# A mixture-of-experts tail: the last pair's products added as rows onto the transposed output sum, two output tiles on ScalarE

### What is the reference?

```python
# x: 448 tokens x 256; 64 experts, 6 per token, at most CAP = 48 rows per expert
buf[e, slot] = x[tok]                        # rows sent to their experts
h = silu(buf @ w_gate) * (buf @ w_up)        # 96 wide, per expert
o = h @ w_down                               # 256 wide, per expert
y = segment_sum(o[e, slot] * weight, tok)    # rows back to their tokens
shared = (silu(x @ ws_gate) * (x @ ws_up)) @ ws_down
out = layernorm(x + y + shared)
layernorm(v) = (v - mean(v)) / sqrt(var(v) + 1e-5)   # over the 256 channels
```

### What was edited?

The combination of pair 30 becomes the last that goes into the transposed sum, so `y_filled` is raised there. The down products of pair 31 come after it. The three groups of `stay_warm` matmuls go. Pair 31 is not combined into the transposed sum: after the eight transposes, its high and low rows are multiplied by `dispT` (tokens as columns of the stationary operand) and accumulate in banks 0 and 1 onto the transposed-back sum, two matmuls of 256 columns per tile. Each bank has its own signal for its add. ACT copies its half of the sum before pair 31's high part, and DVE before the low part. The last outputs of tiles 2 and 3 are made on ACT as `rstd * v + shift`, with `shift = -mean * rstd` from one more DVE instruction; tiles 0 and 1 stay on DVE.

```diff
--- before.py
+++ after.py
@@ -250,6 +250,7 @@
         ve = sb("ve", [P, NT], F32)
         sd = sb("sd", [P, NT], F32)
         rstd = sb("rstd", [P, NT], F32)
+        shift = sb("shift", [P, NT], F32)
 
         gw = sb("gw", [P, CC, E], F32)
         gbias = sb("gbias", [P, E], F32)
@@ -325,6 +326,7 @@
             sem(n) for n in ("gu_filled", "silu_done", "h_ready", "hT_filled", "hT_copied",
                              "dn_filled", "o_high", "o_low", "comb_done"))
         y_filled, y_copied, y_copied_a, yb_filled = sem("y_filled"), sem("y_copied"), sem("y_copied_a"), sem("yb_filled")
+        y_added, shift_set, out_act = sem("y_added"), sem("shift_set"), sem("out_act")
 
         front = Fills(FRONT)
 
@@ -448,7 +450,8 @@
                     if g >= 2:
                         sp.wait_ge(dn_filled, GP * (g - 1))
                     load_experts(g + 2)
-            sp.wait_ge(ln_out, 3 * NT)
+            sp.wait_ge(ln_out, 2 * NT + 2)
+            sp.wait_ge(out_act, 2)
             store(sp, 0)
             sp.wait_ge(out_dma[0], 16)
 
@@ -1025,7 +1028,7 @@
                     pe.wait_ge(o_low, n - 1)
                     cg, cq = divmod(n - 2, GP)
                     pe.wait_ge(dT_dma[cg % 2], 16 * (cg // 2 + 1))
-                    final = n - 2 == GP * NG - 1
+                    final = n - 2 == GP * NG - 2
                     for c in range(CC):
                         for hl in range(2):
                             last = nc.tensor.matmul(batches(y_acc[:, c, :]), o_hl[:, q % 2, hl, P * c:P * (c + 1)],
@@ -1063,20 +1066,25 @@
             for q in range(2 * GP):
                 pair_step(NG // 2 - 1, q, parts="GTDCN" if q < GP else "GTCN")
             pair_step(NG // 2, 0, parts="T")
-            pe.wait_ge(xs_copied, CC * NG)
-            stay_warm(2, 4)
-            pair_step(NG // 2, 0, parts="CN")
-            stay_warm(2, 5)
-            pair_step(NG // 2, 1, parts="C")
-            stay_warm(2, 3)
+            pair_step(NG // 2, 0, parts="C")
+            pair_step(NG // 2, 0, parts="N")
 
             pe.wait_ge(y_copied, 1)
             pe.wait_ge(y_copied_a, 1)
             for j in range(NT):
                 for c in range(CC):
-                    last = nc.tensor.transpose(ps[:, j // 2, C * (j % 2) + P * c:C * (j % 2) + P * (c + 1)],
-                                               yT_sb[:, c, P * j:P * (j + 1)], ident[:])
-            last.then_inc(yb_filled, 1)
+                    nc.tensor.matmul(ps[:, j // 2, C * (j % 2) + P * c:C * (j % 2) + P * (c + 1)],
+                                     yT_sb[:, c, P * j:P * (j + 1)], ident[:], is_transpose=True,
+                                     start=(j % 2 == 0 and c == 0), stop=False, skip_group_check=True)
+            pe.wait_ge(o_high, GP * NG)
+            pe.wait_ge(o_low, GP * NG)
+            pe.wait_ge(dT_dma[(NG - 1) % 2], 16 * ((NG - 1) // 2 + 1))
+            for j in range(NT):
+                for hl in range(2):
+                    last = nc.tensor.matmul(ps[:, j // 2, C * (j % 2):C * (j % 2 + 1)], dispT[:, (NG - 1) % 2, j, GP - 1, :],
+                                            o_hl[:, 1, hl, :], start=False, stop=(hl == 1), skip_group_check=True)
+                if j % 2:
+                    last.then_inc(yb_filled, 1)
 
 
         @block.scalar
@@ -1272,12 +1280,17 @@
                     pair_step(i, q)
             for q in range(2 * GP):
                 pair_step(NG // 2 - 1, q, parts="GDN" if q < GP else "GN")
+            act.wait_ge(y_filled, 2)
+            nc.scalar.copy(yT_sb[:, 0, :], ps[:, 5, :]).then_inc(y_copied_a, 1)
             pair_step(NG // 2, 0, parts="N")
             load_table(5, ACT.Sqrt)
-            act.wait_ge(y_filled, 2)
-            nc.scalar.copy(yT_sb[:, 0, :], ps[:, 5, :]).then_inc(y_copied_a, 1)
             std(4)
-            act.wait_ge(ln_out, 3 * NT)
+            act.wait_ge(shift_set, 1)
+            for j in (2, 3):
+                nc.scalar.activation(x1[:, j, :], x_sb[:, j, :], ACT.Identity, bias=shift[:, j:j + 1],
+                                     scale=rstd[:, j:j + 1]).then_inc(out_act, 1)
+            act.wait_ge(out_act, 2)
+            act.wait_ge(ln_out, 2 * NT + 2)
             store(act, 1)
             act.wait_ge(out_dma[1], 16)
 
@@ -1655,16 +1668,22 @@
                     pair_step(i, q)
             for q in range(2 * GP):
                 pair_step(NG // 2 - 1, q, parts="GTDN" if q < GP else "GTN")
-            pair_step(NG // 2, 0, parts="TN")
+            pair_step(NG // 2, 0, parts="T")
             dve.wait_ge(y_filled, 2)
             nc.vector.tensor_copy(yT_sb[:, 1, :], ps[:, 6, :]).then_inc(y_copied, 1)
-            dve.wait_ge(yb_filled, 1)
+            pair_step(NG // 2, 0, parts="N")
             for i in range(2):
                 x2, total = (m[:, 2 * i:2 * i + 2, :].rearrange("p a c -> p (a c)") for m in (x1, x_sb))
-                last = nc.vector.tensor_tensor(total, x2, ps[:, i, :], ALU.add)
-            chained(last)
+                dve.wait_ge(yb_filled, i + 1)
+                nc.vector.tensor_tensor(total, x2, ps[:, i, :], ALU.add).then_inc(y_added, 1)
+            dve.wait_ge(y_added, 2)
             norm_variance(x_sb)
-            norm_output(x_sb, x1, 4)
+            dve.wait_ge(ln_std, 4)
+            chained(nc.vector.reciprocal(rstd[:], sd[:]))
+            nc.vector.scalar_tensor_tensor(shift[:], mv[:, :, 0], -1.0, rstd[:], ALU.mult, ALU.mult).then_inc(shift_set, 1)
+            for j in (0, 1):
+                nc.vector.tensor_scalar(x1[:, j, :], x_sb[:, j, :], mv[:, j, 0:1], rstd[:, j:j + 1],
+                                        ALU.subtract, ALU.mult).then_inc(ln_out, 1)
 
 
 # ---- launch: one core; inputs and outputs as the reference has them ----
```

### Where does the old version spend its time?

One profiled execution on the slowest core, in us unless ns is written; L12 is line 12 of the kernel. 1 busy time (PEld: TensorE's weight loads), 2 busy tenths in 40 slices (PEclk: granted clock), 3 DMA queues, 4 the chain that ended last, 5 costly groups with the idle time before them and its releaser, 6 DMA issues.

```text
span 453.7 us, 7685 instructions
## 1 busy us (share of the span) xinstructions
PE 420.8 (93%) x2820; PEld 243.2 (54%) x2820; DVE 352.0 (78%) x677; ACT 278.3 (61%) x375; POOL 65.5 (14%) x60
## 2 busy tenths in 40 slices
PE   7998998679999998999999999999988999999991
PEld 4697554234445554455555455555775555555551
DVE  4598658999999879899999998889588555555434
ACT  4545746968959749968769888767533333333240
POOL 6255430010050050060050010000310000000000
PEclk9999999999999999999999999999999999999997
DMA  8954221999979999999999999989998999999201
GB/s 235 382 153 117 82 68 24 198 191 201 196 151 201 171 181 210 220 209 191 210 199 192 167 211 187 172 165 185 223 292 194 214 252 273 251 212 250 48 1 40
DMA packets 234765, 83.03 MB, mean 183 GB/s; under 512 B 194472, under 2 KB 234216, under 8 KB 234472
## 3 DMA queue, kind: packets, MB, share of 16 engines
q1 hardware_dynamic: 234490, 82.31, 90.3%
q10 hardware_dynamic: 238, 0.23, 0.1%
HBM read 33.83 MB, written 0.46 MB: 76 GB/s over the span
## 4 chain that ended last, share of the span: by engine, by line
PE 59%; DVE 18%; DMA 7%; ACT 7%; SPq 5%; issue 3%; DVEq 0%; ACTq 0%
PE ps L790 9%; DVE ra L1449 8%; DVE ra L1424 6%; DMA ra<-ra 6%; PE ps L1004 5%; PE ps L1031 5%; PE ps L962 5%; PE ps L735 4%; PE ps L753 3%; PE ps L755 3%; PE ps L754 3%; PE ps L1015 3%; SPq L393 3%; PE ps L802 2%; ACT ra L1163 2%
## 5 line engine op out<-in xcount | busy, mean ns | idle before, releaser
L1449 DVE SCALAR_TENSOR_TENSOR ra<-ra,rr 128x1500 f16<-128x1500 f32 x56 | 106.6, 1904 | 6.9 <-DMA ra<-ra 4.0
L1154 ACT ACTIVATE ra<-ra,nm 128x1500 f32<-128x1500 f32 x56 | 86.5, 1545 | 31.4 <-DVE nm L1424 31.4
L790 PE MATMUL ps<-ra,c 128*128 128x448 f16 x504 | 103.2, 353 | 2.3 <-DMA ra<-ra 1.7
L1424 DVE CUSTOM_DVE_ANT_0 ra<-ps,rb 128x1500 f32<-128x1500 f32 x56 | 96.3, 1720 | 5.9 <-PE ps L755 4.1
L1163 ACT ACTIVATE ra<-ra,rr 128x1500 f16<-128x1500 f32 x56 | 86.0, 1535 | 13.4 <-issue 12.0
L790 PEld LDWEIGHTS ps<-ra,c 128*128 128x128 f16 x504 | 48.3, 98 | 46.9 <-issue 3.7
L753 PE MATMUL ps<-rb,rc 128*128 128x500 f16 x168 | 63.0, 375 | 6.1 <-DVE nm L1424 3.8
L755 PE MATMUL ps<-rb,rc 128*128 128x500 f16 x168 | 62.8, 374 | 0.0
L754 PE MATMUL ps<-rb,rc 128*128 128x500 f16 x168 | 62.8, 374 | 0.0
L1247 ACT ACTIVATE rb<-ps 128x96 f32<-128x96 f32 x32 | 8.0, 250 | 51.8 <-PE ps L1004 51.8
L497 POOL CAST c<-rb 128x1536 f16<-128x1536 f32 x8 | 11.7, 1463 | 134.4 <-DMA rb<-in_ctx 103.4
(11 more groups left out here) (197 smaller groups left out, 572.2 us busy)
## 6 DMA issues: line engine op xcount, KB each, us to landing
ra<-in_L_ffn_w_gate SPq DMA_DIRECT2D x6, 768.0 KB, 6.5
ra<-in_L_ffn_w_up SPq DMA_DIRECT2D x6, 768.0 KB, 9.6
ra<-in_L_ffn_w_down SPq DMA_DIRECT2D x6, 768.0 KB, 11.1
rb<-in_ctx SPq DMA_DIRECT2D x16, 256.0 KB
ra<-in_L_xattn_Wq SPq DMA_DIRECT2D x1, 2048.0 KB, 11.2
ra<-in_L_xattn_Wo SPq DMA_DIRECT2D x1, 2048.0 KB, 17.5
ra<-ra SPq DMA_TRANSPOSE x124, 4.2
rb<-in_ctx SPq DMA_DIRECT2D x8, 192.0 KB
```

The source lines that it names most:

```text
L790: last = nc.tensor.matmul(o, c16[:, (g // 2) % 4, ch, t, :], PT[:, ph, t, cols], start=(t == 0 and ch == 0 and ph == 0), stop=(t == KT - 1 ...
L1154: nc.scalar.activation(sc[:, n % 3, :], sc[:, n % 3, :], ACT.Exp, bias=nm[:, n % 3:n % 3 + 1], scale=-1.0, accum_out=rs[:, n % 3:n % 3 + 1 ...
L1424: nc.vector.tensor_tensor_reduce(out=sc[:, n % 3, :].rearrange("p (k s) -> p k s", s=KB), in0=ps[:, NB * (n % 2):NB * (n % 2 + 1), 0:KB], ...
L1449: nc.vector.scalar_tensor_tensor(PL[:, m % 2, 0:SK], sc[:, m % 3, :], rr[:, m % 3:m % 3 + 1], PH[:, m % 2, 0:SK], ALU.mult, ALU.subtract). ...
```

### How fast was the old version?

| | us |
|---|---|
| median of 3 runs | 457.64 |
| lowest to highest | 455.84 to 457.72 |
| profiled execution, its own time | 455.56 |
| its span | 453.7 |
| PE busy in the span | 420.8 (93%) |
| DVE busy | 352.0 (78%) |
| ACT busy | 278.3 (61%) |
| span from 444.00 to 453.70: PE busy | 0.61 |
| the same stretch: DVE busy | 4.80 |

### Did it help?

New time over old: 0.9936, so faster.

| | before | after |
|---|---|---|
| median of 21 runs, us | 456.61 | 454.36 |
| lowest to highest | 455.58 to 460.62 | 452.54 to 456.68 |
| profiled execution, its own time | 455.56 | 454.67 |
| its span | 453.7 | 452.9 |

The ratio of after to before is 0.9936, with a 95% interval of 0.992 to 0.9952: 0.64% faster. On 456.61 us that is 2.9 us, between 2.2 and 3.7 us. The two medians lie 2.25 us (0.49%) apart, at the low end of that interval.

The account below looks back on a forecast made before the run. The prediction took the kernel's end as bound by one chain, not by an engine's throughput. Copies 3.1 us earlier, less 0.5 for products, plus 0.2 from outputs gave 2.8 us: 457.64 to 454.8 us, range 453.1 to 456.5.

Parts of the forecast that it names:

- The forecast's rival: TensorE without its fillers: transposes and first products of the tail run at half clock, 1.09 + 0.5 us more.
- The copies of the sum were to start 3.1 us earlier: End of kernel: with pair 30's combination last, copies to SBUF start near 439.65 instead of 442.77 us.
- The four products of pair 31 ahead of the first add: Four products of 256 columns added on the path, 0.5 us; the other four hide under that add.
- Pair 31's own branch: Beside copy and transposes: down products 0.65, high part 0.47, low part 0.48 us; done near 441.3, transposes near 441.5 us.
- The outputs were to be 0.2 us shorter: Last outputs: 1.38 us of DVE becomes a shift, about 0.2 us, and two tiles on ACT, 0.95 us.
- The forecast's price for ACT: ACT's 128x256 operation took 0.47 us, so two output tiles were to take 0.95 us.
- The way to no gain, 457.7 us: Tail: Identity forces an ACT table load before the outputs, 1.28 us, and TensorE runs at half clock, 1.09 + 0.5 us more.

### Why was the prediction right?

The kernel became 0.64% faster (interval 0.48% to 0.80%), 2.9 us by that ratio and 2.25 us by the two medians; a gain of 2.8 us was forecast. The traces show 2.72 us of it in the tail, and its parts are known. That the forecast time, 454.8 us, lay within 0.5 us of the measured 454.36 us is partly luck: it started from 457.64 us, the median of three runs of the kernel before, where 21 runs gave 456.61 us. From there the same 2.8 us would have given 453.8 us.

**Main cause: the last pair of experts, pair 31, no longer stands between the output sum and its copy.** TensorE used to add pair 31 into the transposed sum before that could be copied, so the copies waited for that pair's down products, its two output parts on ACT and DVE, and 0.92 us of matmuls. Now the copies start after pair 30, and pair 31 is worked out while they and the transposes run. The stretch from the start of TensorE's last transpose of hidden rows (called the last hidden transpose below) to the first add of the output sum was 6.33 us before. With only the zero matmuls taken out it was 5.28 us; with the pair moved as well it was 3.71 us. That is 1.57 us net: the copies start 2.01 us earlier (1.39 instead of 3.40 us after the last hidden transpose), and the new products take 0.44 us. Part of the 2.01 us comes from the order: with the pair out of the way, pair 30's combination goes ahead of pair 31's down products. Without the zero matmuls but in the old order it started 1.24 us after the last hidden transpose (442.36 - 441.12), in the changed kernel 0.44 us, so about 0.8 us is the order's and 1.2 us the pair's. That is an estimate from these rows; no run moved the pair and kept the old order.

**Second cause: the zero matmuls.** The forecast said that fillers, these matmuls on zeros, stood between, and counted their time in the 3.1 us without giving it a share. It is 1.05 us (6.33 to 5.28 us). A filler that is still running when the next operands are there delays them. Without the fillers the down products started 0.66 us after the last hidden transpose instead of 1.07 us, and the last combination 1.79 us after them instead of 2.43 us. With four of the twelve put back into the changed kernel, the first add came 0.54 us later. The forecast's rival had the clock fall without the fillers. It did not: the eight fp32 transposes of the sum took 1.09 us in all six kernels, and the granted clock was 1.00 in the stretches of 2 us in which they ran.

**The copies of the sum were to start 3.1 us earlier:** 3.07 us measured. The combination of pair 30 started 0.44 us after the last hidden transpose where 0.39 was assumed, a difference of 0.05 us.

**The four products of pair 31 ahead of the first add were to cost 0.5 us:** 0.44 us measured, from the first transpose to the first add with and without them (1.57 and 1.13 us). The estimate scaled four matmuls of 448 columns by the columns. The Trainium skill (TensorE: Matmul & The Clock Gate, Back-to-back issue gap) gives N/2.4 + 2.5 ns as the gap of an isolated matmul to the next at the higher clock, an estimate of 109 ns at N = 256. The trace comes out at that figure, though each product here has a weight load of its own: eight products of 272 ns each in 1.03 us are (1030 - 272)/7 = 108 ns apart.

**Pair 31's own branch (down products, high part, low part) was to end 0.2 us before the transposes:** it held, but barely. The low part was done at 442.83 + 0.48 = 443.31 us and the first product started at 443.42, a margin of 0.11 us. The product started one step of 0.12 us behind the last transpose, as the transposes did behind each other, so it did not wait. The small margin also says what is left here. The first add waits for four transposes of the second bank that it doesn't need, 0.37 us; doing the first bank's products ahead of them would gain about 0.1 us at most, unless pair 31's branch were shortened too, an estimate from these rows.

**The outputs were to be 0.2 us shorter, with two of four tiles on ACT: the one term that was clearly mis-sized.** It was 0.1 us: in the changed kernel with all four tiles on DVE the stretch from the reciprocal to the store took 1.63 us, with two on ACT 1.53 us. The forecast's price for ACT was that of a 128x256 operation reading PSUM with one per-row operand, 0.47 us. The real one reads SBUF with two per-row operands, scale and bias, and took 0.592 us, 1.09 us for both. The Trainium skill (ScalarE: Activation LUTs, What ACT_TABLE_LOAD costs) has 186 ns + 0.833 ns per element and about 93 ns for each per-row operand: an estimate of 585 ns with two of them and 492 ns with one, near the 592 and 473 ns of the traces. No run changed the operands one by one, so the share of each is argued and not shown.

**The way to no gain, 457.7 us, by one more table load on ACT and a halved clock:** neither came about. No table load stands between ACT's square root (447.43 us) and its outputs, which start 0.03 us after the shift ends; the last one ran at 442.82 us, beside the transposes. The Trainium skill (ScalarE: Activation LUTs, Table sets: the hidden batching unit) says that cheap functions such as identity are in every set, and this trace agrees for the set of the square root.

The profiled spans, 453.7 and 452.9 us, would have shown less than a third of the gain: the trace of after reached the router 2.0 us late. The same point moved between 326.5 and 329.3 us over the six traces, with the same code up to it. In the changed kernel's trace 1.75 of the 2.0 us were there by 46 us into the span, where TensorE waited 2.54 instead of 1.26 us for DVE; what held DVE up stays open.

### What carries over to other kernels?

When a reduction ends in a copy and a second layout, ask whether its last term can be added in the second layout: that term's chain then runs beside the copy, at the price of the products that the next reader waits for (four here, 0.44 us). Fillers that keep TensorE busy cost whatever they overrun the moment the operands are there; see whether the clock holds without them. Compare small changes near the end of a kernel from an event that both traces share, not by their spans.

### What did the runs show of the hardware?

The granted clock stayed at its higher level through gaps of TensorE. The busy times of the changed kernel in stretches of 2 us around the transposes (stretch, its length, then busy us and count of PE, PEld, DVE, ACT and POOL, the granted clock PEclk, the DMA share and GB/s):

```profile
440.00:442.00 2.00, 1.83 (x12) 0.70 (x10) 1.01 (x3) 0.43 (x2) 0.00 (x0) 1.00 0.00 0
442.00:444.00 2.00, 1.80 (x18) 1.41 (x15) 0.91 (x2) 1.97 (x3) 0.00 (x0) 1.00 0.00 0
444.00:446.00 2.00, 0.45 (x5) 0.16 (x2) 1.91 (x4) 0.30 (x2) 0.00 (x0) 1.00 0.00 0
446.00:448.00 2.00, 0.00 (x0) 0.00 (x0) 1.62 (x11) 0.21 (x1) 0.00 (x0) 0.63 0.00 0
```

Matmuls were busy for 1.83, 1.80 and 0.45 us of 2.00 and the clock was 1.00; it fell to 0.63 of full speed, a mean of both levels, in the stretch with no matmul at all. There it costs nothing, since no matmul follows.

Eight fp32 transposes of 128x128 and eight f16 products of 128x256 ran back to back into the same PSUM banks, the second adding onto the first: the products' first start (443.42) lies before the modelled end of the transposes (442.48 + 1.09 = 443.57), so going from one kind to the other cost no gap that these rows show.
